# Second layer's attention pipeline: inverse root on ScalarE, a new order on every engine, values two pairs behind

## Chip, cores, metric

One Trainium2 chip, the same program on its 8 cores, each with a batch row of 512 tokens by 128 features; the cores exchange nothing. The metric is the device time of the slowest core in microseconds (us). PE is TensorE, PEld its weight loads, DVE VectorE, ACT ScalarE, POOL GpSimd, SP SyncE. Every engine works through its own queue in order; a `wait_ge` on a semaphore holds everything queued behind it.

## The reference

Two transformer layers, each with an attention and a feed-forward block inside `x = x + layernorm(block(layernorm(x)))`. The first has windowed attention with a latent branch and a ternary MLP, the last block is a mixture of 8 experts with top 2. The change is in the third block, causal attention of 16 heads of 64:

```python
q = _rmsnorm(q, q_norm_w)          # x / sqrt(mean(x*x) + 1e-6) * w
k = _rmsnorm(k, k_norm_w)
q = _rope(q, cos, sin)
k = _rope(k, cos, sin)
attn = jnp.einsum('bhtd,bhsd->bhts', q, k) * D ** (-0.5)
attn = jax.nn.softmax(jnp.where(causal, attn, -jnp.inf), axis=-1)
out = jnp.einsum('bhts,bhsd->bhtd', attn, v)
return jnp.einsum('bte,ce->btc', out.reshape(B, T, H * D), wo)
```

## The kernel before

Tokens lie in four tiles of 128. The third block works on eight pairs of heads in a software pipeline written out by hand: on PE, ACT, DVE and POOL a loop over a stage number `s` issues that engine's part for several pairs at once (`pair_at(s, k)` is pair s + k if it exists). A pair passes through these steps:

- `project(p, kind)`, PE: q, k and v (kinds 0, 1, 2) into PSUM, in banks 6, 0, 2 for the first three pairs and in bank 6 for all later ones, so each later projection waits for the tile before it to be read.
- `take_tile(p, a)`, ACT: copy of the q or k tile (L602) and its squares (L605). `cosines` (L1425) and `sum_squares` (L1433), DVE. `rotate(p, a)`, POOL: two sine products (L438, L439), the power -0.5 of the sums on 128x8 (L441), an add (L444), a multiply by the root (L449).
- `turn_part`, PE: transposes (L974); `high_part` (ACT, L609) and `low_part` (DVE, L1437) split them into two bf16 parts.
- `rows1(p, 0..2)`, PE: scores by rows in banks 4 and 5; `unit_max`, DVE (L1449); `turn_max1`, PE (L1034), and `copy_max1`, ACT (L621, tile `nmT`) turn the maxima.
- `columns(p, 0..2)`, PE: transposed scores less the maxima, in banks 0 to 3 by turns; `exponents`, ACT (L631 bf16, L632 f32 back into PSUM); `low_weights`, DVE (L1457).
- `high_values` and `low_values` (L613, L1441) split v. `values1(p, hh)`, PE: weights times v, in bank 4 + hh; `attention_rows`, DVE (L1465, L1466) divide.
- `turn_chunk(k)`, `take_chunk(k)` (L638), `output(k)`: transposes, copy and output projection of one pair's rows, placed by the table `OUT_AT`.

POOL also has `split_chunk` (L351), 12 weight chunks of the expert block less their high halves, placed by `SPLIT_AT`; SP loads chunk k behind split k - 2, and the chunks from 4 on wait for the last `turn_part`, since their place held the rotated tiles. The final block begins only when all are split. ACT evaluates functions out of a table set; four `ACT_TABLE_LOAD`s are placed by the compiler, one ahead of the first copy, of the first square root (L486), of the first exponent of this block (L631) and of the first Gelu (L685). All of PE's matmuls go through the helper at L694.

## Time and profile before

| | us |
|---|---|
| median of 3 runs | 323.48 (323.05 to 324.94) |
| the profiled execution | 322.21 |
| its span, slowest core (core 7) | 320.4 |
| busy: PE, DVE, ACT, POOL | 261.2, 202.9, 167.7, 181.1 |

The rows below come from core 7. In windows the number in brackets is the count of instructions, then come the granted TensorE clock as a share of 2.4 GHz, the share of busy DMA and GB/s. In timelines and groups the bracket or the last column is the idle time of the engine just before, and what ended it.

### The profile page before, as it was taken

How to read it: one execution, taken by the hardware profiler on the slowest of the kernel's cores; microseconds unless marked ns; L12 is line 12 of the kernel's file. 1: busy time of each engine (PE TensorE's matmuls, PEld its weight loads, DVE VectorE, ACT ScalarE, POOL GpSimd, SP SyncE). 2: the span in 40 equal slices, each digit the busy share in tenths (PEclk: the TensorE clock that was granted, in tenths of full speed). 3: DMA queues.
4: the chain of work that ended last, by engine and by line, in shares of the span. 5: the costliest groups of instructions: out<-in, count | busy, mean ns of one | idle time of the engine just before them, and what ended most of it. 6: DMA issues, size and time to landing. Idle time of an engine off the chain costs nothing.

```text
span 320.4 us, 6908 instructions; the slowest of 8 cores (317.4 to 320.4 us)
## 1 busy us (share of the span) xinstructions
PE 261.2 (82%) x2767; PEld 190.5 (59%) x2767; DVE 202.9 (63%) x476; ACT 167.7 (52%) x291; POOL 181.1 (57%) x162
## 2 busy tenths in 40 slices
PE   7799979997566475877978877788899989999980
PEld 2345647663235364545756655667755979999970
DVE  4666484385584547797898898562544865555555
ACT  1367944452122415977558584564503666666640
POOL 2333069800001999999999996666111465555551
PEclk9799999999697859999999999999999999999996
DMA  6999200150000400020120200354000000000001
GB/s 146 239 150 253 88 2 2 16 118 0 2 0 3 129 1 2 0 68 17 51 68 2 66 3 2 99 165 134 2 2 0 2 0 3 3 2 0 2 2 33
DMA packets 7039, 15.03 MB, mean 47 GB/s; under 512 B 1984, under 2 KB 4192, under 8 KB 6624
## 3 DMA queue, kind: packets, MB, share of 16 engines
q1 hardware_dynamic: 6288, 11.08, 11.9%
q0 software_dynamic: 288, 3.15, 6.0%
q10 hardware_dynamic: 432, 0.37, 0.7%
q8 instruction: 22, 0.36, 0.5%
q14 instruction: 9, 0.07, 0.1%
HBM read 17.48 MB, written 0.26 MB: 55 GB/s over the span
## 4 chain that ended last, share of the span: by engine, by line
PE 46%; POOL 20%; DVE 15%; ACT 8%; issue 7%; DMA 1%; POOLq 1%; DVEq 0%; ACTq 0%
PE ps L694 42%; POOL rinv L441 6%; POOL gu_b L449 3%; POOL gu_b L444 3%; POOL stage L438 3%; POOL stage L439 3%; POOL down_b L351 2%; DVE mxw L1449 1%; DVE bst L1182 1%; ACT ps L632 1%; DVE region L1457 1%; PE ps L1064 1%; DMA x<-in_x 1%; POOL region L469 1%; ACT region L631 1%
## 5 line engine op out<-in xcount | busy, mean ns | idle before, releaser
L694 PE MATMUL ps<-region 128*128 128x256 bf16 (+7 forms) x428 | 53.7, 288 | 5.3 <-DVE mxw L1449 3.8
L469 POOL TENSOR_TENSOR region<-stage,region 128x512 bf16<-128x512 f32 x32 | 37.0, 1163 | 31.9 <-ACT region L679 31.8
L694 PE MATMUL ps<-masks_b,ident_b 128*128 128x128 bf16 (+2 forms) x265 | 47.5, 288 | 3.3 <-ACT nmT L621 1.9
L694 PE MATMUL ps<-xh,gu_b 128*128 128x256 bf16 x384 | 46.6, 273 | 0.0
L1551 DVE TENSOR_TENSOR stage<-region,ps 128x256 f32<-128x256 f32 x64 | 26.2, 419 | 24.9 <-ACT region L685 24.8
L694 PEld LDWEIGHTS ps<-xh,gu_b 128*128 128x128 bf16 x384 | 36.4, 98 | 3.7
L694 PEld LDWEIGHTS ps<-region 64*128 64x128 bf16 (+3 forms) x428 | 24.9, 98 | 22.2 <-DVE mxw L1449 6.2
L694 PEld LDWEIGHTS ps<-masks_b,ident_b 128*128 128x128 bf16 x265 | 20.7, 98 | 25.0 <-issue 10.0
L631 ACT ACTIVATE region<-ps 128x1024 bf16<-128x1024 f32 (+1 forms) x24 | 21.2, 882 | 23.4 <-PE ps L694 22.9
L685 ACT ACTIVATE region<-ps 128x256 f32<-128x256 f32 x64 | 23.8, 384 | 18.0 <-PE ps L694 17.9
L1449 DVE TENSOR_REDUCE mxw<-ps 128x2 bf16<-128x1024 f32 (+3 forms) x32 | 25.7, 824 | 9.8 <-PE ps L694 9.7
L694 PE MATMUL ps<-wqkv_f,norm 128*128 128x128 f32 x192 | 29.9, 308 | 1.6 <-DVE gu_b L1425 0.8
L1457 DVE TENSOR_TENSOR region<-ps,region 128x1024 bf16<-128x1024 f32 (+1 forms) x24 | 24.9, 1041 | 7.6 <-ACT ps L632 7.6
L694 PEld LDWEIGHTS ps<-wqkv_f,norm 128*128 128x128 f32 x192 | 26.4, 215 | 3.6 <-DVE gu_b L1425 2.2
L694 PE MATMUL ps<-down_b,region 128*128 128x128 bf16 x384 | 26.5, 219 | 2.0 <-POOL region L469 2.0
L1260 DVE TENSOR_REDUCE mxb<-ps 128x2 bf16<-128x512 f32 (+1 forms) x28 | 18.2, 687 | 15.0 <-PE ps L694 14.7
L438 POOL TENSOR_TENSOR stage<-gu_b,csq 128x256 f32<-128x256 f32 x16 | 11.6, 727 | 27.1 <-ACT gu_b L602 27.1
L441 POOL TENSOR_TENSOR rinv<-ve,mhalf 128x8 f32<-128x8 f32 x16 | 26.4, 1652 | 0.4 <-DVE ve L1433 0.4
L694 PEld LDWEIGHTS ps<-down_b,region 128*128 128x128 bf16 x384 | 23.7, 98 | 3.6 <-POOL region L469 3.0
L974 PE MATMUL ps<-c_ident_f,gu_b 128*128 128x128 f32 x64 | 10.9, 296 | 14.6 <-POOL gu_b L449 12.1
L694 PE MATMUL ps<-vmem,region 128*128 128x65 bf16 x480 | 16.1, 193 | 7.4 <-ACT nmT L621 5.8
L679 ACT CAST region<-stage 128x512 bf16<-128x512 f32 x32 | 19.6, 613 | 3.4 <-DVE stage L1551 3.4
(198 smaller groups left out, 482.4 us busy)
## 6 DMA issues: line engine op xcount, KB each, us to landing
gu_b<-in_gu POOLq DMA_DIRECT2D x1, 2048.0 KB, 18.5
stage<-in_gu SPq DMA_DIRECT2D x4, 512.0 KB, 3.8
first_w<-in_gu SPq DMA_DIRECT2D x4, 512.0 KB, 4.7
wqkv_f<-in_wqkv SPq DMA_DIRECT2D x1, 1536.0 KB, 23.1
down_b<-in_down POOLq DMA_DIRECT2D x1, 1024.0 KB, 9.3
stage<-in_down SPq DMA_DIRECT2D x2, 512.0 KB, 4.1
first_w<-in_down SPq DMA_DIRECT2D x2, 512.0 KB, 5.4
first_w<-in_w SPq DMA_DIRECT2D x2, 256.0 KB, 4.8
```

Of the source, the lines that this page charges most:

```text
L438: pool.tensor_tensor(dst[:, :, :, 0:half], src[:, :, :, half:HD1], sines(0, half), ALU.mult)
L441: pool.tensor_tensor(rinv[:, a, :], ve1[:, a, :], mhalf, ALU.pow).then_inc(b_rinv, 1)
L469: pool.tensor_tensor(h1[:, n % 4, 1, :], h1f[:, n % 4, :], h1[:, n % 4, 0, :], ALU.subtract)\
L631: act.activation(dst, src, ACT.Exp, scale=SCALE1).then_inc(e1, 1)
L679: act.copy(h1[:, n % 4, 0, :], h1f[:, n % 4, :]).then_inc(h1_hi, 1)
L685: act.activation(gact[:, k % RING, :], ps[:, k % RING, 0:256], ACT.Gelu).then_inc(gelu_done, 1)
L694: return pe.matmul(o, l, r, start=start, stop=stop, skip_group_check=True)
L974: last = pe.transpose(ps[:, 7, t * P:(t + 1) * P], src, ident_f)
L1260: dve.tensor_reduce(mxb[:, g, qb, 2 * half:2 * half + nh], bank(n % 2).rearrange("p (h n) -> p h n", h=nh), X, ALU.max).then_inc(mx0_done, 1)
L1449: last = dve.tensor_reduce(mxw[:, p % 2, qb, :].rearrange("p (h d) -> p h d", h=2)[:, :, 0:1], ps[:, 4:6, col:col + (qb + 1) * P], X, ALU.max)
L1457: dve.tensor_tensor(q[:, 1], ps[:, slot1(i):slot1(i) + 2, 0:(b - a) // 2], q[:, 0], ALU.subtract)\
L1551: dve.tensor_tensor(h1f[:, n % 4, 256 * half:256 * half + 256], gact[:, k % RING, :], ps[:, k % RING, 256:512], ALU.mult).then_inc(h1_read ...
```

## The change

The inverse root goes from POOL's power to ACT, as exp(-0.5 ln(mean + eps)) in the new `root_unit`; the eps comes in as bias, so the ninth column of each square group (65 wide, set to eps) goes. POOL's `rotate` is split into `sine_part` and `rotate`, and its second half for k runs one loop round later. Four table loads are placed by hand. The loops of PE, ACT and DVE have a new order; `values1` of pair s - 2 stands at the head of stage s instead of that of s - 1 at its end, head 1 ahead of head 0, and the loop has one stage more. Output chunks and weight chunks get new places, with a table of their own for ACT (`TAKE_AT`). Left out below: names of semaphores, buffer widths.

```diff
@@ -56,8 +56,9 @@
...
 NU1 = len(ROW_UNITS)
-OUT_AT = {(5, 3): (0,), (6, 0): (1,), (6, 1): (2,), (6, 2): (3,), (6, 3): (4,), (7, 0): (5,), (7, 3): (6,), (8, 3): (7,)}
-SPLIT_AT = {-1: 1, 0: 1, 1: 1, 2: 1, 5: 2, 6: 3, 7: 3}
+OUT_AT = {(6, 0): (0,), (6, 1): (1,), (6, 2): (2,), (6, 3): (3,), (6, 4): (4,), (7, 2): (5,), (9, 4): (6, 7)}
+TAKE_AT = {(6, 0): (0,), (6, 1): (1,), (6, 2): (2, 3), (7, 0): (4,), (7, 2): (5,), (8, 0): (6, 7)}
+SPLIT_AT = {1: 1, 2: 1, 3: 1, 4: 1}
@@ -417,16 +414,13 @@
...
             pool.memset(v1[:, :, :, 0, HD1:HD1 + 1], 1.0)
-            pool.wait_ge(quantized, 2)
-            for a in range(2):
-                pool.memset(sq[a][:, :, HD1:HD1 + 1], RMS_EPS)
...
-            def rotate(p, a):
+            def sine_part(p, a):
@@ -437,8 +431,10 @@
...
-                pool.wait_ge(b_red, n + 1)
-                pool.tensor_tensor(rinv[:, a, :], ve1[:, a, :], mhalf, ALU.pow).then_inc(b_rinv, 1)
+            def rotate(p, a):
+                n = 2 * p + a
@@ -451,13 +447,17 @@
...
             chunk = 0
-            for s in range(-FILL, PAIRS + 1):
-                for p in pair_at(s, 3):
-                    rotate(p, 0)
-                    rotate(p, 1)
+            for s in range(-FILL, PAIRS - 2):
+                rest, new = pair_at(s, 2), pair_at(s, 3)
...
                     chunk += 1
+                for p in rest:
+                    rotate(p, 1)
+                for p in new:
+                    sine_part(p, 0)
+                    rotate(p, 0)
+                    sine_part(p, 1)
@@ -486,6 +486,7 @@
...
+            act.preload_act_table_set("natural_log_exp_and_others")
@@ -580,6 +581,7 @@
...
             act.copy(mixT, bank(4)).then_inc(mixT_ready, 1)
+            act.preload_act_table_set("sqrt_and_others")
@@ -592,17 +594,32 @@
...
+            act.preload_act_table_set("natural_log_exp_and_others")
...
-            def take_tile(p, a):
+            def copy_tile(p, a):
...
                 act.copy(qraw[a], bank(tile_bank(p, a))).then_inc(b_copied, 1)
+            def square_tile(p, a):
+                n = 2 * p + a
+                act.wait_ge(pj, 3 * p + a + 1)
...
                     act.wait_ge(b_red, n - 1)
-                act.activation(sq[a][:, :, 0:HD1], bank(tile_bank(p, a)).rearrange("p (k d) -> p k d", d=HD1), ACT.Square, scale=float(HD1 ** -0.5)).then_inc(b_sq, 1)
+                act.activation(sq[a], bank(tile_bank(p, a)), ACT.Square, scale=float(HD1 ** -0.5)).then_inc(b_sq, 1)
+            def root_unit(p, a):
+                n = 2 * p + a
+                act.wait_ge(b_red, n + 1)
+                act.activation(ve1[:, a, :], ve1[:, a, :], ACT.Ln, bias=eps_rms[:, 0:1]).then_inc(b_ln, 1)
+                act.wait_ge(b_ln, n + 1)
+                if n >= 2:
+                    act.wait_ge(b_zn, n - 1)
+                act.activation(rinv[:, a, :], ve1[:, a, :], ACT.Exp, scale=-0.5).then_inc(b_rinv, 1)
@@ -637,40 +654,48 @@
                     act.wait_ge(out_ps, k - 2)
                 act.copy(aoT[k % 3], bank(6)).then_inc(aoT_ready, 1)
 
-            def take_beside(s, part):
-                for k in OUT_AT.get((s, part), ()):
+            def take_beside(p, part):
+                for k in TAKE_AT.get((p, part), ()):
                     take_chunk(k)
 
-            for s in range(-FILL, PAIRS + 1):
-                now, rows, turn, new = (pair_at(s, k) for k in (0, 1, 2, 3))
+            for s in range(-FILL - 1, PAIRS):
+                now, rows, turn, new, ahead = (pair_at(s, k) for k in range(5))
                 for p in now:
-                    exponents(p, 0)
-                    take_beside(s, 0)
-                for p in new:
-                    take_tile(p, 0)
+                    take_beside(p, 1)
+                    exponents(p, 1)
                 for p in turn:
                     high_part(p, 0)
+                for p in new:
+                    square_tile(p, 1)
+                    copy_tile(p, 1)
                 for p in now:
-                    exponents(p, 1)
-                    take_beside(s, 1)
+                    take_beside(p, 2)
+                    exponents(p, 2)
                 for p in new:
-                    take_tile(p, 1)
+                    root_unit(p, 0)
+                for p in rows:
+                    copy_max1(p)
+                for p in new:
+                    high_values(p)
                 for p in turn:
                     high_part(p, 1)
-                for p in now:
-                    exponents(p, 2)
-                    take_beside(s, 2)
                 for p in new:
-                    high_values(p)
+                    root_unit(p, 1)
                 for p in rows:
-                    copy_max1(p)
-                take_beside(s, 3)
+                    take_beside(p, 0)
+                    exponents(p, 0)
+                for p in ahead:
+                    copy_tile(p, 0)
+                    square_tile(p, 0)
+            take_beside(PAIRS, 0)
 
             act.wait_ge(xmT_ps, 1)
             act.copy(xmT, bank(7))
             act.copy(xh[:, 0, :], bank(7)).then_inc(xh_hi, 1)
             act.wait_ge(lg_max, 1)
             act.activation(pr[:, :, :], pr[:, :, :], ACT.Exp).then_inc(lg_exp, 1)
+            act.preload_act_table_set("gelu_and_others")
 
             def high_h1(n):
                 act.wait_ge(h1_ready, 2 * n + 2)
@@ -1006,7 +1031,7 @@
...
-            def rows1(p, u, s):
+            def rows1(p, u):
@@ -1014,8 +1039,8 @@
...
                         pe.wait_ge(nm_ready, p)
-                    if before(s, -1):
-                        pe.wait_ge(ao_done, 2 * before(s, -1))
+                    if p > 2:
+                        pe.wait_ge(ao_done, 2 * (p - 2))
@@ -1034,16 +1059,17 @@
...
-            def values1(p, hh, s):
-                if hh == 0:
+            def values1(p, hh):
+                if hh:
...
                         pe.wait_ge(v1_ones, 1)
-                    if before(s, 2):
-                        pe.wait_ge(nm_ready, before(s, 2))
+                    pe.wait_ge(mx1_done, NU1 * min(p + 3, PAIRS))
+                else:
+                    pe.wait_ge(nm_ready, min(p + 3, PAIRS))
                 if p:
-                    pe.wait_ge(ao_done, 2 * p - 1 + hh)
+                    pe.wait_ge(ao_done, 2 * p - hh)
@@ -1081,39 +1107,41 @@
                     turn_chunk(k)
 
             pe.wait_ge(sel_set, 1)
-            for s in range(-FILL, PAIRS + 1):
-                last, now, rows, turn, new = (pair_at(s, k) for k in (-1, 0, 1, 2, 3))
+            for s in range(-FILL, PAIRS + 2):
+                last, now, rows, turn, new = (pair_at(s, k) for k in (-2, 0, 1, 2, 3))
+                for p in now:
+                    turn_max1(p)
+                for p in last:
+                    values1(p, 1)
+                for p in turn:
+                    project(p, 2)
+                for p in rows:
+                    turn_part(p, 1)
+                for p in last:
+                    values1(p, 0)
+                chunk_beside(s, 0)
                 for p in now:
                     columns(p, 0)
-                    chunk_beside(s, 0)
+                    chunk_beside(s, 1)
                 for p in rows:
-                    rows1(p, 0, s)
+                    rows1(p, 0)
                 for p in new:
                     project(p, 0)
+                for p in now:
+                    columns(p, 1)
+                    chunk_beside(s, 2)
+                for p in rows:
+                    rows1(p, 1)
+                    chunk_beside(s, 3)
                 for p in turn:
                     turn_part(p, 0)
-                for p in rows:
-                    rows1(p, 1, s)
-                for p in now:
-                    columns(p, 1)
-                    chunk_beside(s, 1)
                 for p in new:
                     project(p, 1)
                 for p in rows:
-                    rows1(p, 2, s)
-                for p in turn:
-                    turn_part(p, 1)
+                    rows1(p, 2)
                 for p in now:
                     columns(p, 2)
-                    chunk_beside(s, 2)
-                for p in new:
-                    project(p, 2)
-                for p in rows:
-                    turn_max1(p)
-                for p in last:
-                    values1(p, 0, s)
-                    values1(p, 1, s)
-                chunk_beside(s, 3)
+                chunk_beside(s, 4)
             output(PAIRS - 1).then_inc(y_ps, 1)
 
 
@@ -1419,6 +1447,7 @@
...
                 n = 2 * p + a
+                dve.wait_ge(b_copied, n + 1)
@@ -1430,7 +1459,7 @@
...
                     dve.wait_ge(b_rinv, n - 1)
-                dve.tensor_reduce(ve1[:, a, :], sq[a], X, ALU.add).then_inc(b_red, 1)
+                dve.tensor_reduce(ve1[:, a, :], sq[a].rearrange("p (k d) -> p k d", d=HD1), X, ALU.add).then_inc(b_red, 1)
@@ -1460,43 +1489,42 @@
             def attention_rows(p, hh):
 
                 h = 2 * p + hh
-                dve.wait_ge(pv1, h + 1)
+                dve.wait_ge(pv1, 2 * p + 2 - hh)
                 src = ps[:, 4 + hh, 0:260].rearrange("p (t d) -> p t d", t=T)
                 step(dve.reciprocal(r1[:, hh, :], src[:, :, HD1]))
                 dve.tensor_tensor(ao[:, :, h * HD1:(h + 1) * HD1], src[:, :, 0:HD1],
                                   r1[:, hh, :].unsqueeze(2).to_broadcast([P, T, HD1]), ALU.mult).then_inc(ao_done, 1)
 
-            for s in range(-FILL, PAIRS + 1):
-                last, now, rows, turn, new = (pair_at(s, k) for k in (-1, 0, 1, 2, 3))
-                for p in rows:
-                    unit_max(p, 0)
-                for p in now:
-                    low_weights(p, 0)
-                for p in new:
-                    cosines(p, 0)
-                for p in rows:
-                    unit_max(p, 1)
-                for p in new:
-                    sum_squares(p, 0)
-                for p in turn:
-                    low_part(p, 0)
-                for p in new:
-                    cosines(p, 1)
-                for p in rows:
-                    unit_max(p, 2)
-                for p in now:
-                    low_weights(p, 1)
+            for s in range(-FILL - 1, PAIRS + 1):
+                last, now, rows, turn, new, ahead = (pair_at(s, k) for k in range(-1, 5))
                 for p in new:
                     sum_squares(p, 1)
-                for p in turn:
-                    low_part(p, 1)
-                for p in new:
-                    low_values(p)
                 for p in now:
                     low_weights(p, 2)
                 for p in last:
+                    attention_rows(p, 1)
                     attention_rows(p, 0)
-                    attention_rows(p, 1)
+                for p in new:
+                    low_values(p)
+                for p in turn:
+                    low_part(p, 1)
+                    unit_max(p, 0)
+                for p in rows:
+                    low_weights(p, 0)
+                for p in ahead:
+                    cosines(p, 0)
+                for p in turn:
+                    unit_max(p, 1)
+                for p in ahead:
+                    sum_squares(p, 0)
+                for p in turn:
+                    unit_max(p, 2)
+                for p in new:
+                    low_part(p, 0)
+                for p in ahead:
+                    cosines(p, 1)
+                for p in rows:
+                    low_weights(p, 1)
 
 
             add_block(7, 2)
```

## Rows read from the trace of the kernel before

**Rows 1.** Windows of the loop: stretch, length, then busy time of each engine, clock, DMA.

```profile
100.57:128.04 27.47, 18.91 (x108) 16.58 (x109) 14.71 (x23) 11.04 (x21) 23.89 (x23) 0.70 0.14 39
128.04:139.55 11.51, 9.39 (x92) 6.42 (x93) 9.23 (x13) 10.37 (x15) 11.35 (x12) 1.00 0.04 5
139.55:154.22 14.67, 11.12 (x152) 8.29 (x153) 12.25 (x19) 9.23 (x14) 14.51 (x13) 1.00 0.23 67
...
167.50:180.77 13.27, 11.02 (x159) 8.28 (x156) 11.38 (x19) 9.12 (x14) 13.03 (x13) 1.00 0.14 41
...
221.34:236.09 14.75, 12.83 (x207) 10.65 (x205) 5.29 (x12) 7.15 (x10) 2.94 (x2) 1.00 0.06 20
236.09:320.40 84.31, 74.14 (x817) 63.54 (x815) 49.44 (x159) 42.55 (x100) 40.35 (x35) 0.97 0.02 4
```

**Rows 2.** Waits of 100 to 155 us: who waited for whom, total, times, longest.

```profile
PE ps L974 <- POOL gu_b L449: 10.4, 6, 3.2
```

**Rows 3.** GpSimd's groups of 103 to 197 us: shapes, count, busy us, mean ns, idle.

```profile
L441 POOL TENSOR_TENSOR rinv<-ve,mhalf 128x8 f32<-128x8 f32 x16 | 26.4, 1649 | 0.4 <-DVE ve L1433 0.4
L444 POOL TENSOR_TENSOR gu_b<-gu_b,stage 128x512 f32<-128x512 f32 x16 | 20.3, 1267 | 0.0
L449 POOL TENSOR_TENSOR gu_b<-gu_b,rinv 128x512 f32<-128x512 f32 x16 | 16.7, 1042 | 1.3
L438 POOL TENSOR_TENSOR stage<-gu_b,csq 128x256 f32<-128x256 f32 x16 | 11.6, 725 | 26.6 <-ACT gu_b L602 26.6
```

**Rows 4.** TensorE's timeline in one stage: start, us, instruction, idle before it.

```profile
172.69 1.16 PE L694 MATMUL ps<-wqkv_f,norm 128*128 128x128 f32 x8 [0.27 <-DVE gu_b L1425]
...
175.18 0.63 PE L974 MATMUL ps<-c_ident_f,gu_b 128*128 128x128 f32 x4 [0.78 <-DVE region L1437]
...
178.92 2.00 PE L694 MATMUL ps<-vmem,region 128*128 128x65 bf16 x60 [1.16 <-ACT nmT L621]
180.77 0.27 PE L694 MATMUL ps<-masks_b,ident_b 128*128 128x128 bf16 x2
...
181.85 0.38 PE L694 MATMUL ps<-region 64*128 64x512 bf16 x2
```

**Rows 5.** GpSimd's timeline: first and last of the eight expert chunks.

```profile
201.32 2.12 POOL L351 TENSOR_TENSOR gu_b<-stage,gu_b 128x1024 bf16<-128x1024 f32 x1 [3.76 <-PE ps L974]
...
224.39 2.13 POOL L351 TENSOR_TENSOR gu_b<-first_w,gu_b 128x1024 bf16<-128x1024 f32 x1 [2.23 <-DMA first_w<-in_gu]
```

**Rows 6.** ScalarE's groups of the whole span.

```profile
L631 ACT ACTIVATE region<-ps 128x1024 bf16<-128x1024 f32 x16 | 16.4, 1024 | 22.7 <-PE ps L694 22.7
...
L486 ACT ACTIVATE ve<-mv,eps_ln 128x4 f32<-128x4 f32 x4 | 1.2, 297 | 11.3 <-DVE mv L1185 11.3
...
L531 ACT ACTIVATE gz<-gz 128x16 f32<-128x16 f32 x1 | 0.2, 216 | 3.0 <-DVE gz L1363 3.0
```

**Rows 7.** ScalarE's timeline: the input copy and two table loads.

```profile
99.89 0.59 ACT L481 COPY norm<-ps 128x512 f32<-128x512 f32 x1 [1.78 <-PE ps L705]
...
128.00 1.28 ACT L631 ACT_TABLE_LOAD   x1
...
247.02 1.28 ACT L685 ACT_TABLE_LOAD   x1
```

**Rows 8.** Windows of two stretches of the fill, columns as in rows 1.

```profile
107.00:109.00 2.00, 0.32 (x3) 0.13 (x2) 0.38 (x1) 1.09 (x2) 1.92 (x2) 1.00 0.65 213
111.00:113.00 2.00, 0.44 (x3) 0.15 (x1) 0.33 (x1) 1.09 (x2) 2.00 (x2) 0.50 0.00 0
```

**Rows 9.** VectorE's timeline in one stage.

```profile
163.38 1.21 DVE L1457 TENSOR_TENSOR region<-ps,region 128x1024 bf16<-128x1024 f32 x1
164.51 0.68 DVE L1433 TENSOR_REDUCE ve<-first_w 128x8 f32<-128x520 f32 x1
165.11 0.68 DVE L1437 TENSOR_TENSOR region<-ps,region 128x512 bf16<-128x512 f32 x1
...
180.38 0.42 DVE L1466 TENSOR_TENSOR region<-ps,r 128x256 f32<-128x256 f32 x1
```

More of the change, by code:

```diff
@@ L101, in build @@
         bdmask = c["small"][:, 8:8 + 2 * LD].rearrange("p (c d) -> p c d", c=2)
-        mhalf = sb("mhalf", [P, 2 * T])[:, :]
+        mhalf = sb("mhalf", [P, T])[:, :]
         onesf = sb("onesf", [P, P])
@@ L180, in build @@
         rot2 = [stage[:, 0, 512 * a:512 * a + 512] for a in range(2)]
-        sq = [first_w[:, 1024 + 520 * a:1544 + 520 * a].rearrange("p (k d) -> p k d", d=HD1 + 1) for a in range(2)]
+        sq = [first_w[:, 1024 + 512 * a:1536 + 512 * a] for a in range(2)]
         v1 = vmem[:, :].bitcast(BF16).rearrange("p (t h k d) -> p t h k d", t=T, h=H, k=2)
@@ L276, in slot1 @@
             return 2 * (i % 2)
-        def before(s, ahead):
-            return min(max(s + ahead, 0), PAIRS)
         def staged_chunk(k):
```

4 lines of the change are left out of this document (2 added, 2 removed).

## The prediction

> **What bounds the kernel now.** I cut the span into stretches first [rows 1]: the rewritten loop runs from 100.57 us, when the layer's input is there, to 236.09, when the first statistics of its output start. Marks inside it are the starts of `columns(s, 0)` on TensorE. The loop has two regimes.
>
> The fill (100.57 to 128.04) and the two stages behind it (11.51 and 14.67 us) belong to GpSimd: it is busy 23.89 us of the fill and 14.51 of 14.67. TensorE's transposes of the scaled q and k wait 10.4 us for GpSimd's last multiply there [rows 2]. A unit (one of 16 q or k tiles) costs GpSimd two sine products, a power, an add and a multiply [rows 3], 5.4 us added up and 5.33 from unit to unit, since records overlap slightly. The power alone, on 8 columns, is 1.65.
>
> From 154.22 on, three stages last 13.3 each (one stands in the rows) though GpSimd is ahead (a pair without a chunk is 10.7). No engine is full: in 167.50 to 180.77 VectorE is busy 11.38, TensorE 11.02, ScalarE 9.12 [rows 1]. The time goes into hand-overs: TensorE stands 0.27 us before a projection, 0.78 before the second transposes (for `low_part`) and 1.16 before the values (for `copy_max1`) [rows 4], while ScalarE's exponents of the next pair wait for the values to clear out of TensorE's queue. So this is a ring of three in-order queues, two stages long in regime, and order is what it is made of.
>
> **The change, part by part.**
>
> *Power off GpSimd.* It removes 16 x 1.65 = 26.4 us from GpSimd [rows 3]. A unit then costs 5.33 - 1.62 = 3.7 (0.68 + 0.69 + 1.34 + 1.0), a pair 7.4, with a split chunk of 2.13 [rows 5] 9.5. ScalarE gains per unit an `Ln` with a bias operand and an `Exp`, both 8 columns wide, with a wait between. The nearest rows are the root with bias (0.297) and the gate's exponent on 16 columns (0.216) [rows 6]: 0.5 a unit. From above, two 512-column copies (0.59 each [rows 7]) bound it at 1.2, from below the two small records overlapped, 0.4. Per stage ScalarE is 3.7 (four 1024-column exponents at 0.93) + 1.0 + 8 x 0.48 = 8.6 now; with roots 9.6, at worst 11.0. It stays under VectorE, below, so I charge nothing in regime. The new wait lets GpSimd stand some 2.5 us at its multiply (the exponent of the root is queued behind two exponent pieces). Queued behind it are the other sine product and the chunk; TensorE wants the result a stage later, so that is covered. VectorE sums 512 instead of 520 columns: 0.01, nothing.
>
> *Table loads.* There are four of 1.28 before and four after. Three keep their places (start, before the square root, behind the router's exponent at 247.02); the one at 128.00 moves to about 98.1, where ScalarE idles 1.8 us [rows 7]. That one delayed the first exponents by about 0.2 (columns done about 129.1, exponent at 129.34): nothing. The Trainium skill (page "ScalarE: Activation LUTs", section "What ACT_TABLE_LOAD costs") budgets 2.66 us for every switch, with a drain; by that the moved load would also be hidden except for some 0.9 us at the layer's input. The trace shows the next activation at 248.32, 1.30 after that load's start, and that decides.
>
> *Fill.* GpSimd's first product is free at 107.1 instead of 109.3 (no power: 103.4 + 1.37 + 1.34 + 1.0), the second at 110.9 instead of 114.6. Behind it I follow the queues: transposes 0.5, high part 0.6, `rows1(0,0)` 0.4, maximum 1.2, then copy, square and cosines of the next tile 1.8 (they now stand ahead of the second maximum), maximum 1.2, rows 0.35, maximum 0.6, with hops: `turn_max1(0)` at 117.9, and after projection and transposes (1.8) `columns(0,0)` at 119.7. That is at full TensorE clock. In the trace TensorE's granted clock is full (2.4 GHz) at 107 to 109, after the projections, and 0.50 (1.2 GHz) in 111 to 113 after TensorE stood waiting for GpSimd [rows 8]. At half clock the same path is 2.4 longer, 122.1. The new fill leaves TensorE idle less, but not never. I take the middle, 120.9: **7.1 us gained**, bounds 5.9 and 8.3.
>
> *Stages in regime.* Costs from start to next start: VectorE's 512-column operations 0.60, 1024-column ones 1.13 to 1.15 [rows 9]. A stage has nine of the first (5.4), three of the second (3.4), the middle maximum 1.2 and two attention rows, each a short reciprocal and 0.42 less overlap, 1.1: **11.1**. TensorE: `columns` 1.1 (180.77 to 181.85), 1.3 and 0.75, rows 0.43 + 0.6 + 0.35, three projections 2.95, two transposes 1.0, `turn_max1` 0.3, values 1.85 [rows 4]: 10.6. I laid the new order out by hand, time zero at `turn_max1(s)`. TensorE: values of head 1 to 1.2, projection of v to 2.2, transposes 2.7, values of head 0 3.6, `columns(s,0)` 4.7, rows 5.1, projection 6.1, `columns(s,1)` 7.4, rows 8.0, transposes 8.5. ScalarE: exponents 4.7 to 6.6, copy and square 7.5. VectorE: attention rows 3.4 to 4.5, low values 5.1, low part 5.7, maximum 6.8, low weights 8.0, cosines 8.6, middle maximum 9.8, sum of squares 10.4. TensorE then projects at 8.7 (0.2 idle), takes rows at 9.9 to 10.25 (0.2 idle) and the last columns to 11.0; VectorE's third maximum waits 0.08 for the rows, ends at 11.1, and the next `turn_max1` starts at **11.2**. The other rings close shorter: out of the values through attention rows, maxima and back is 10.8. So the values' wait for `copy_max1` is gone, since that copy now comes 1.3 us ahead of need; next late is VectorE itself.
>
> Stage by stage: C0 to C1 has neither values nor attention rows (VectorE 10.0) 10.1; C1 to C2 takes values in 11.9; three at 11.2; C5 to C6 has no new pair but a chain columns, exponents, weights, maxima 10.0. C6 to C7 holds four output chunks (projection 1.0 and transposes 0.5 each) beside columns, rows and the values of pair 5, with `take_chunk` in between: 13.1. The end has two pairs of values, exponents of pair 7, and three chunks whose copies nothing covers: 15.15, against 14.75 now, because values two pairs behind come after everything else. Sum 93.85 against 108.05 [rows 1]: **14.2 gained**.
>
> *Behind the loop.* 84.31 us stay. The weight chunks must be split before the final norm: eight from 201.32, the last at 224.39 [rows 5], 25.2 us. They now start when the last transposes are done, about 185.1, and end at 210.5; the norm's statistics come at 218.6. Cover of 8 us; if it went, each further microsecond of the loop's gain would be lost here.
>
> Sum: 7.1 + 14.2 = 21.3. The profiled execution took 322.2 (span 320.4 and 1.8 around it), 1.3 below the median of 323.5. So 300.9 beside the profile, **302.1** as a median.
>
> **Rivals.**
> *A: the queues couple worse than my layout.* Three places have under 0.2 us to spare (rows behind the attention rows, the projection behind low values, low weights behind the exponents). If each regime stage loses half of today's idle, 1.1 us, over seven stages: 302 + 7.7 = 310. For it: today's stage loses 2.2 us in just this way. Against: VectorE's and the rings' sums leave 0.4.
> *B: only GpSimd's relief counts*, and the regime stays at 13.27 (12.1 without values). Then the loop gives 2.0 + 0.2 + 3 x 2.07 + about 3.4 less: 314.
> *C: the set changes at every root.* If `Ln` and `Exp` drew a load each, ScalarE would gain 2 x 2 x 1.28 = 5.1 a stage and be the bound at 14.7: 4.6 + 2.8 + 3 x 3.5 = 17.9 in the stages, 5 in the fill: 325, slower than now; it passes 323.5 from about 1.2 us a load on. Against it: the diff places four loads by hand, at four places outside the loop. The skill's same page (section "Table sets: the hidden batching unit") has exponent and logarithm together in one set, so it counts no load here; with its 2.66 a switch the case would be worse still.
> *D: more than forecast.* Full clock through the fill (1.2) and an end as short as today's or shorter, with a period of 11.1: 296 to 298, until the split chunks bind.
> *E: nothing moves*, because another wait of like size takes each place: 323.
>
> **How the numbers follow.** The forecast's own range is 297.5 to 306: the fill's bounds are +-1.2, the period 11.1 to 11.6 over seven stages, the chunks and the end +-1.5. Chances: forecast 0.60, A 0.20, B 0.08, C 0.03, D 0.06, E 0.03. To leave out no more than 2 in 10 the range takes in A and part of D: 297 to 312. A difference of 0.5% is about what a measurement of this kernel can tell from none. Faster by that: all but C and E, and a remainder, 0.95; same 0.02; slower 0.03.
>
> **What would show it.** Right: no power rows on GpSimd and two 8-column activations of together about 0.5 per unit; `columns(0,0)` between 119.7 and 122.1; distances of about 11.2 between the first columns of stages 2 to 5 with VectorE busy over 95% of them; no wait of the values for `nmT`; the last split chunk ahead of the final norm. Wrong: the distances near 12.3 with TensorE or VectorE waiting for exponents, or ScalarE busy at 11 or more; a clock at half far beyond 111; an output tail longer than 15 us. The largest single risk is that a queue order which closes at 11.2 on paper closes at more on the chip.

## The result, and the profile after

The changed kernel takes **300.63 us** (median), the kernel before 323.48; the ratio is 0.9297, interval 0.9265 to 0.9329. Forecast: 302.1, range 297 to 312. One of the five executions took 320.8 us, with the four cores of one die at a granted clock of 0.85; ratios leave such executions out. The profiled execution has a span of 298.9 us against 320.4, 21.5 less: 20.1 inside the loop and 1.5 before its first projection. That start scatters over the cores anyway (97.4 to 100.6 us before, 97.5 to 99.4 after), so the 1.5 isn't the change's.

Nor is 20.1 all of its gain, as the profiled core is the slowest of eight. From the first projection to the first statistics of the output it takes 135.5 to 135.8 us on the eight cores before and 115.4 on this core after, but 113.6 on 10 of the 16 core records that two profiled executions of the changed kernel hold: 22.0 less, close to what the medians say (22.9, and 22.4 when both kernels ran again).

The page after: busy times, and the chain that ended last.

```profile
PE 259.7 (87%) x2767; PEld 190.6 (64%) x2767; DVE 201.8 (68%) x476; ACT 173.0 (58%) x323; POOL 155.3 (52%) x144
...
PE 45%; DVE 30%; ACT 10%; issue 8%; POOL 4%; DMA 1%; POOLq 0%; DVEq 0%; ACTq 0%
```

GpSimd, 20% of that chain before, is 4% of it now. The windows that answer to [rows 1], cut at the same marks (the loop's first projection, the starts of the first columns of pairs 0, 1, 2 and so on, the output's first statistics); behind the length stand busy time and instructions of PE, PEld, DVE, ACT and POOL, then granted clock, DMA share and GB/s:

```profile
99.11:119.26 20.15, 16.76 (x108) 14.80 (x109) 13.54 (x21) 12.26 (x29) 16.63 (x19) 0.76 0.20 54
119.26:129.51 10.25, 8.96 (x94) 6.35 (x92) 9.61 (x14) 9.72 (x19) 9.14 (x11) 1.00 0.00 0
129.51:140.69 11.18, 10.70 (x154) 8.26 (x152) 11.08 (x17) 10.65 (x21) 10.32 (x11) 1.00 0.16 50
140.69:151.92 11.23, 10.87 (x158) 8.30 (x155) 11.15 (x19) 9.72 (x19) 9.40 (x10) 1.00 0.15 49
...
174.39:185.74 11.35, 9.69 (x139) 6.89 (x135) 9.53 (x17) 6.81 (x11) 3.80 (x4) 0.85 0.00 1
185.74:198.92 13.18, 12.81 (x170) 9.99 (x168) 7.70 (x11) 8.24 (x12) 8.13 (x5) 1.00 0.50 144
198.92:214.54 15.62, 13.06 (x211) 10.60 (x208) 5.99 (x14) 6.46 (x9) 7.78 (x4) 1.00 0.28 84
214.54:298.90 84.36, 74.14 (x817) 63.56 (x815) 49.58 (x159) 42.62 (x100) 40.33 (x35) 0.96 0.02 5
```

The fill went from 27.47 to 20.15. From the second pair on a stage lasts 11.2 (three alike, one shown) instead of 13.27 to 14.67, with VectorE busy 11.15 of 11.23. What follows the loop is unchanged. VectorE's timeline in one such stage, against [rows 9] (start, duration, line, operation, count):

```profile
154.04 1.22 DVE L1478 TENSOR_REDUCE mxw<-ps 128x2 bf16<-128x1024 f32 x1
155.24 1.23 DVE L1486 TENSOR_TENSOR region<-ps,region 128x1024 bf16<-128x1024 f32 x1
156.38 0.68 DVE L1454 TENSOR_TENSOR gu_b<-ps,csq 128x512 f32<-128x512 f32 x1
156.98 1.29 DVE L1478 TENSOR_REDUCE mxw<-ps 128x2 bf16<-128x768 f32 x2
158.17 0.68 DVE L1462 TENSOR_REDUCE ve<-first_w 128x8 f32<-128x512 f32 x1
158.86 0.70 DVE L1478 TENSOR_REDUCE mxw<-ps 128x2 bf16<-128x512 f32 x1
159.47 0.68 DVE L1466 TENSOR_TENSOR region<-ps,region 128x512 bf16<-128x512 f32 x1
160.06 0.68 DVE L1454 TENSOR_TENSOR gu_b<-ps,csq 128x512 f32<-128x512 f32 x1
```

No row has idle time in brackets, but brackets stand only above 0.15 us. Two starts come late by less: 155.24 is 1.20 behind the start before it, and 158.86 is 0.69 behind; run 7 below shows the same two steps in 1.13 and 0.59. VectorE waits there a little, first for the exponents (ScalarE's end at 155.21), then for TensorE's row scores (run 6 makes that second wait visible). The root on ScalarE, from its timeline in the same stage:

```profile
160.53 0.28 ACT L618 ACTIVATE ve<-ve,eps_rms 128x8 f32<-128x8 f32 x1
160.84 0.21 ACT L622 ACTIVATE rinv<-ve 128x8 f32<-128x8 f32 x1
160.96 0.58 ACT L638 ACTIVATE nmT<-ps 128x512 bf16<-128x512 bf16 x1
```

GpSimd's multiply behind it, from GpSimd's timeline:

```profile
161.18 1.04 POOL L445 TENSOR_TENSOR gu_b<-gu_b,rinv 128x512 f32<-128x512 f32 x1 [1.68 <-issue]
```

From the logarithm's start to the next activation it is 0.43 us, for 1.65 of power on GpSimd [rows 3].

### The profile page after: what moved, and what is told of

The parts are those of the page before. It is cut to its first block, busy times and chain, and to the rows that moved or that the text cites. A ratio compares the mean times of both kernels' runs of the same rounds, so it can differ in the third digit from the quotient of the medians.

```text
span 298.9 us, 6958 instructions; the slowest of 8 cores (295.5 to 298.9 us)
## 1 busy us (share of the span) xinstructions
PE 259.7 (87%) x2767; PEld 190.6 (64%) x2767; DVE 201.8 (68%) x476; ACT 173.0 (58%) x323; POOL 155.3 (52%) x144
## 4 chain that ended last, share of the span: by engine, by line
PE 45%; DVE 30%; ACT 10%; issue 8%; POOL 4%; DMA 1%; POOLq 0%; DVEq 0%; ACTq 0%
PE ps L719 40%; DVE mxw L1478 5%; DVE region L1486 5%; DVE bst L1210 2%; DVE ve L1462 2%; DVE gu_b L1454 2%; DMA x<-in_x 1%; ACT ps L649 1%; DVE region L1466 1%; POOL region L469 1%; DVE vmem L1470 1%; DVE x L1244 1%; ACT region L648 1%; POOL rstd L353 1%; PE ps L730 1%
## 5 line engine op out<-in xcount | busy, mean ns | idle before, releaser
L719 PEld LDWEIGHTS ps<-region 64*128 64x128 bf16 (+3 forms) x428 | 25.1, 98 | 21.4 <-DVE mxw L1478 4.0
L1288 DVE TENSOR_REDUCE mxb<-ps 128x2 bf16<-128x512 f32 (+1 forms) x28 | 18.2, 687 | 15.0 <-PE ps L719 14.7
L432 POOL TENSOR_TENSOR stage<-gu_b,csq 128x256 f32<-128x256 f32 x16 | 11.6, 724 | 26.7 <-ACT gu_b L605 26.7
L704 ACT CAST region<-stage 128x512 bf16<-128x512 f32 x32 | 19.6, 613 | 3.5 <-DVE stage L1579 3.5
L649 ACT ACTIVATE ps<-ps 128x1024 f32<-128x1024 f32 (+1 forms) x24 | 21.2, 883 | 0.0
L440 POOL TENSOR_TENSOR gu_b<-gu_b,stage 128x512 f32<-128x512 f32 x16 | 20.3, 1267 | 0.9
L445 POOL TENSOR_TENSOR gu_b<-gu_b,rinv 128x512 f32<-128x512 f32 x16 | 16.7, 1042 | 7.4 <-issue 5.0
```

Of the source, the lines that this page charges most:

```text
L440: pool.tensor_tensor(rot1[a], rot1[a], rot2[a], ALU.add).then_inc(b_z, 1)
L445: pool.tensor_tensor(zn[p % 2][a].rearrange("p (k d) -> p k d", d=HD1), rot1[a].rearrange("p (k d) -> p k d", d=HD1), rinv[:, a, :].unsque ...
L649: act.activation(src, src, ACT.Exp, scale=SCALE1).then_inc(e1, 1)
L704: act.copy(h1[:, n % 4, 0, :], h1f[:, n % 4, :]).then_inc(h1_hi, 1)
L719: return pe.matmul(o, l, r, start=start, stop=stop, skip_group_check=True)
L1288: dve.tensor_reduce(mxb[:, g, qb, 2 * half:2 * half + nh], bank(n % 2).rearrange("p (h n) -> p h n", h=nh), X, ALU.max).then_inc(mx0_done, 1)
```

## The experiments

Three questions: what does each half of the change bring; does the order need the hand-placed table loads and the second pair of delay; and what holds a stage at 11.23. Times of runs 1 to 5 are set against the kernel before (323.1 us beside runs 1, 2, 3 and 5, 322.8 beside run 4). The small effects are read against the changed kernel run again (300.36). It ran beside v's cut of run 6, and beside runs 7 and 8, where the kernel before took 322.72; the cuts of q's and k's sums and run 9 were timed at another time, where that took 322.76. The surer measure is the stage's length, which repeats within 0.04 us over stages and cores.

**1. The new order, with the power left on GpSimd.**

```diff
             def rotate(p, a):
...
+                pool.wait_ge(b_red, n + 1)
+                pool.tensor_tensor(rinv[:, a, :], ve1[:, a, :], mhalf, ALU.pow).then_inc(b_rinv, 1)
...
-                for p in new:
-                    root_unit(p, 0)
```

> The new order with the power put back on GpSimd (the eps of 1e-6 is left out of the root here). My theory: GpSimd again needs 5.33 us a unit and 2.13 a chunk, 12 units x 5.33 + 4 x 2.13 = 72.5 us from the fourth unit to the sixteenth, so the transposes of the last pair come about 13 us later than in the changed kernel and so does the end: 313 to 315 us, with TensorE waiting for GpSimd's multiply in every stage. Rival, that the new order alone is the gain and GpSimd costs only the fill: about 307.5.

317.1 us, ratio 0.9811 (0.9789 to 0.9834). A stage:

```profile
157.62:170.35 12.73, 11.01 (x156) 8.31 (x153) 11.24 (x19) 8.92 (x15) 12.57 (x12) 1.00 0.12 32
```

GpSimd is busy 12.57 of 12.73: it is the bound, as a pair with a chunk costs it 5.33 + 5.33 + 2.1 = 12.8. Its rows start without a gap: the same multiply begins at 158.15 and at 170.89, 12.74 later. TensorE waits for VectorE's cosines (1.36 us at one projection in a stage), not for the multiply, as I had written. The order alone brings 2%. It is 2 us short of what I expected of it. Most of that lies ahead of the last transposes, which come 98.5 us behind the first projection on six cores, for 83.3 in the changed kernel, 15.2 later where I had 13; why isn't shown.

**2. The old order, with the root on ScalarE** and its four table loads placed by hand; values one pair behind, as before.

```diff
-                pool.tensor_tensor(rinv[:, a, :], ve1[:, a, :], mhalf, ALU.pow).then_inc(b_rinv, 1)
...
+                    take_tile(p, 1)
+                    root_unit(p, 0)
...
+                    copy_max1(p)
+                    root_unit(p, 1)
```

> The kernel before with only the root moved to ScalarE (with the four hand-placed table loads). My theory: the fill gets about 7 us shorter and the stage that GpSimd bound (14.67) falls to the ring's 13.3, but the regime stays at 13.3 a stage: 315 to 316 us. Rival, that the root's move alone is most of the gain: 308 or less. Rival, that the added activations lengthen the old ring, where ScalarE's copy of the maxima is on the chain: 318 or more.

314.83 us, 0.9736 (0.9714 to 0.9759). The stage, by the window from values to values:

```profile
157.12:170.39 13.27, 11.03 (x153) 8.29 (x154) 11.37 (x19) 9.90 (x19) 9.48 (x10) 1.00 0.14 42
```

TensorE's timeline where it begins:

```profile
157.12 2.01 PE L707 MATMUL ps<-vmem,region 128*128 128x65 bf16 x60 [1.15 <-ACT nmT L629]
```

It is the 13.27 of before with the same wait of the values for the row maxima [rows 4]. All that this kernel gains lies ahead of the first values, which come 43.5 us behind the first projection on six cores, for 51.8 before. Alone the halves bring about 6 and 8 us, together 23. In a full stage each takes away one of two bounds that lie close to each other (GpSimd with a weight chunk at 12.7, the old order at 13.3), and only without both does a stage reach 11.2.

**3. The new order, values one pair behind instead of two.**

```diff
-                last, now, rows, turn, new = (pair_at(s, k) for k in (-2, 0, 1, 2, 3))
+                last, now, rows, turn, new = (pair_at(s, k) for k in (-1, 0, 1, 2, 3))
```

> The changed kernel with the values one pair behind instead of two, everything else in the new order. My theory: the values then wait for the last low weights, which VectorE reaches 3.6 us after the last rows; the ring values, projection, columns, rows, VectorE's queue and weights closes at about 14.0 a stage, 2.8 more than 11.2, in five stages, less 2 us of a shorter end: 312 to 316 us. Rival, that the distance of two is not needed and order does it: 299 to 301.

334.86 us, 1.0351 (1.0313 to 1.0389): slower than before, and a miss of mine by 20 us. TensorE's timeline in a full stage:

```profile
163.44 1.83 PE L719 MATMUL ps<-vmem,region 128*128 128x65 bf16 x30 [3.11 <-DVE region L1486]
```

VectorE's, at the two attention rows:

```profile
165.31 0.18 DVE L1494 RECIPROCAL r<-ps 128x4 f32<-128x4 f32 x1 [1.93 <-PE ps L719]
...
169.50 0.18 DVE L1494 RECIPROCAL r<-ps 128x4 f32<-128x4 f32 x1 [3.55 <-PE ps L719]
```

Windows around the pause, the granted clock third from the end:

```profile
160.00:162.00 2.00, 0.33 (x4) 0.15 (x4) 2.00 (x3) 1.82 (x5) 0.50 (x1) 1.00 0.00 0
162.00:164.00 2.00, 0.56 (x11) 0.56 (x12) 1.38 (x3) 0.00 (x0) 2.00 (x4) 0.57 0.00 0
164.00:166.00 2.00, 2.00 (x28) 2.00 (x26) 0.61 (x2) 0.00 (x0) 2.00 (x2) 0.50 0.00 0
```

That the values would wait for the last low weights I had expected, at 14.0 a stage (14.4 in run 4, where the clock stays up). Two things I had left out. VectorE's next items, the attention rows, need those values, so the two engines take turns. And in TensorE's pause of 3.1 us the granted clock falls from 1.00 to 0.50 (2.4 to 1.2 GHz), so what follows it takes nearly twice as long (values 1.83 for 1.08). The stage is 17.06 us.

**4. The same, with ten clock-keeping products in that pause.**

```diff
+                    if s < PAIRS - 2:
+                        pe.wait_ge(b_t1, 2 * (s + 2) + 2)
+                        keep_clock_up(10, 6, ident_b, masks_b[:, 0:512])
                     values1(p, 1)
```

> The kernel of the values one pair behind (334.9 us), with 10 clock-keeping products on TensorE in its first five full stages, in the 3.1 us that it waits there for the low weights. It tells how much of that kernel's 17.06 us stage is the lower clock and how much the order. Theory: with the clock at 1.00 the values, the projection of v, the transposes and the values again (5.86 us at the lower clock in that kernel) take 3.4 us, and a stage 14.6 us: 321 to 326 us in all. The rest of the distance to 11.23 is VectorE, which waits in its queue for the values of both heads, with the next pair's low parts and maxima behind. Rival (the clock costs nothing, since VectorE is what is late): 16.5 us and more, over 330 us.

322.64 us, 1.0007 (0.9986 to 1.0029), as expected: 12 us less for 50 products whose results nobody reads. A full stage's window:

```profile
131.68:146.09 14.41, 13.15 (x164) 9.15 (x164) 11.36 (x19) 9.72 (x18) 9.46 (x10) 1.00 0.12 38
```

So of the 5.8 us by which the one-pair stage is longer than the two-pair one, 2.65 are the clock and 3.2 the turns (VectorE still waits 1.19 and 1.69 for the two values in a stage). Two pairs of delay are worth 34 us in this order, of which 12 are the lower clock. Without the second pair the rest of the change gains nothing.

**5. The changed kernel without its four hand-placed table loads.**

```diff
-            act.preload_act_table_set("natural_log_exp_and_others")
...
-            act.preload_act_table_set("sqrt_and_others")
```

> The changed kernel without the four hand-placed table loads, so that the compiler places them: the program then holds 35 loads, one before nearly every logarithm and exponential of the root. By the price that the prediction gave its third rival (5.1 us of loads a stage on ScalarE, which then binds at 14.7): 320 to 326 us, about the time of the kernel before or above. Rival, that ScalarE's slack and the a stage of distance to GpSimd hide most of it: 303 to 308.

336.88 us, 1.043 (1.0411 to 1.0448). ScalarE's timeline at one root:

```profile
156.27 1.28 ACT L615 ACT_TABLE_LOAD   x1
157.56 0.30 ACT L615 ACTIVATE ve<-ve,eps_rms 128x8 f32<-128x8 f32 x1
157.88 1.28 ACT L619 ACT_TABLE_LOAD   x1
159.18 0.21 ACT L619 ACTIVATE rinv<-ve 128x8 f32<-128x8 f32 x1
159.29 0.58 ACT L635 ACTIVATE nmT<-ps 128x512 bf16<-128x512 bf16 x1
```

The compiler's own placement puts a load ahead of every logarithm and every exponent behind one, 35 in all for 4. My rival C was thus real, four lines of code away, and priced too low (325). A full stage:

```profile
159.93:175.22 15.29, 12.28 (x152) 9.46 (x152) 11.27 (x18) 14.82 (x23) 9.43 (x10) 0.89 0.11 35
```

ScalarE is busy 14.82, which is what C had (14.7); the stage is 15.3 to 15.7 on this core. More of the miss lies where I had charged little or nothing. The fill is 28.3 for 20.2 (8.2 more, 5 priced), the two stages behind it 11.6 longer (7.4 priced), the sixth 3.2 longer (nothing priced). The loads hold up ScalarE's copies: between 100 and 230 us TensorE waits 9.6 us for the copy of the row maxima and 12.6 for VectorE's cosines, and its clock falls in the pauses (0.64 from 169 to 171 us). The four lines were taken out together, so no run prices one of them. The Trainium skill (page "ScalarE: Activation LUTs", section "Table sets: the hidden batching unit") counts one load for a logarithm followed by an exponent, as one set holds both. The trace agrees only where that set is named by hand. Its 2.66 us for a switch (section "What ACT_TABLE_LOAD costs") doesn't show: the logarithm starts 1.29 us after its load does.

**6. Work taken off VectorE, in three places.** My prediction had named VectorE as what is late in a stage. The first run cuts v's low part, the other two each one of the two sums of squares, by 0.4 to 0.5 us, so that part of v's precision is left out, and q or k is divided by the root of a part of its squares (the second fence shows q's; k's has `a == 1`):

```diff
-                dve.tensor_tensor(v1[:, :, 2 * p:2 * p + 2, 1, 0:HD1], heads_of(bank(tile_bank(p, 2))),
+                dve.tensor_tensor(v1[:, :, 2 * p:2 * p + 2, 1, 0:4], heads_of(bank(tile_bank(p, 2)))[:, :, :, 0:4],
```

```diff
+                part = sq[a].rearrange("p (k d) -> p k d", d=HD1)
+                dve.tensor_reduce(ve1[:, a, :], part[:, :, 0:4] if a == 0 else part, X, ALU.add).then_inc(b_red, 1)
```

> The changed kernel with VectorE's low part of v cut from 512 to 32 elements a partition (4 of 64 columns of a head); the rest of the low part is zeros, so that part of v's precision is left out of the output. VectorE loses about 0.5 us in each of the eight stages that holds this operation (0.684 us for 512 elements in the changed kernel). Theory (in a full stage VectorE bounds: busy 11.15 of 11.23 us, while TensorE is busy 10.87): the five full stages shorten by what TensorE leaves, 0.3 to 0.5 us each, and the stages that fill are bound elsewhere: -1.5 to -2.5 us against the changed kernel of the same call. Rival (TensorE and the loops of waits through it set the stage, and VectorE is merely busy beside them): 0 to -0.5 us.

> The changed kernel with VectorE's sum of squares of q's tile alone cut to 4 of 64 columns (its root is then that of a part of the squares, which is left out of what q is divided by). VectorE loses about 0.46 us in a stage, as it did where v's low part was cut, but at another place: between low weights and the third row maxima, behind which TensorE starts the values. New theory (a full stage's 11.23 us is a loop of three engines: TensorE's values to columns of part 0, 1.9 us of ScalarE's exponents, then 4.3 us of VectorE from the low weights to the last row maxima; VectorE's own work is another loop of 11.05): the stage shortens by 0.35 to 0.46 us, to 10.78 to 10.9 us. Rival (VectorE's own work bounds, or a loop without VectorE): the two cuts of one size do the same, and as v's low part changed nothing the stage stays 11.2 us. Time against the changed kernel (300.4 us): theory -1.5 to -3, rival 0; the sixth stage's granted clock may add or take 1.

> The changed kernel with VectorE's sum of squares of k's tile alone cut to 4 of 64 columns: the same 0.46 us off VectorE, ahead of the low weights of part 2, where the new theory has room. Theory: the full stage stays 11.23 us to 0.05; VectorE shows idle time at its wait for the exponents instead. The fill may win up to 1 us, where a unit's sum stands in its chain. Time 299.5 to 300.8 us. Rival (any work off VectorE counts): stage 10.8 us.

They are compared with the changed kernel run again:

> The changed kernel unaltered, on the same chip and in the same rounds as its variants below, which are compared with it. 300 to 301.5 us.

302.04, 300.6 and 302.06 us, against 300.36. The window of a full stage with v's cut:

```profile
152.53:163.76 11.23, 10.76 (x154) 8.27 (x152) 10.77 (x19) 9.71 (x19) 9.39 (x10) 1.00 0.16 48
```

and with q's sum cut:

```profile
152.02:163.25 11.23, 10.87 (x154) 8.31 (x152) 10.65 (x19) 9.72 (x19) 9.41 (x10) 1.00 0.17 48
```

VectorE is busy 0.4 to 0.5 less (0.4 in the third, too), and the stage is 11.23 in all three. VectorE does not hold it, though it is busy 99% of it in the changed kernel. (That two of the three are 1.7 us slower has its cause in the sixth stage; the last section has it.) With the second of these runs my next theory fell as well, which had the sum of q between the low weights and the last maxima in the loop. What came in its place on VectorE, in its timeline, was a wait of the last maximum for TensorE:

```profile
159.20 0.17 DVE L1463 TENSOR_REDUCE ve<-first_w 128x8 f32<-128x32 f32 x1
159.88 0.70 DVE L1479 TENSOR_REDUCE mxw<-ps 128x2 bf16<-128x512 f32 x1 [0.51 <-PE ps L719]
```

**7. Work added to VectorE:** each sum of squares made twice.

```diff
+                dve.tensor_reduce(ve_x[:, a, :], sq[a].rearrange("p (k d) -> p k d", d=HD1), X, ALU.add)
```

> The changed kernel with each of VectorE's sums of squares made twice, the second copy into an unused place: 0.676 us more for each of 16, 1.35 us in a stage. Theory (VectorE bounds the full stages; in the fill the sum stands in the chain of a unit): 1.35 us in each of the four to five full stages, and part of it in the fill's: +7 to +10 us against the changed kernel of the same call. Rival (TensorE bounds): the first 0.3 us of a stage are free and the time then follows VectorE, or less: under +4 us.

309.17 us, 8.8 above the changed kernel; a full stage's window, VectorE busy 12.17 of 12.24:

```profile
145.48:157.72 12.24, 10.96 (x154) 8.31 (x152) 12.17 (x21) 10.01 (x19) 9.40 (x10) 1.00 0.15 46
```

Two sums add 1.2 us (0.6 from start to start), the stage grew by 1.01. So VectorE's own round is 12.24 - 1.2 = 11.04, and something else, longer by 0.19, holds 11.23. VectorE's timeline bears it out:

```profile
149.12 1.22 DVE L1480 TENSOR_REDUCE mxw<-ps 128x2 bf16<-128x1024 f32 x1
150.25 1.21 DVE L1488 TENSOR_TENSOR region<-ps,region 128x1024 bf16<-128x1024 f32 x1
...
153.77 0.67 DVE L1464 TENSOR_REDUCE ve<-first_w 128x8 f32<-128x512 f32 x1
154.36 0.68 DVE L1480 TENSOR_REDUCE mxw<-ps 128x2 bf16<-128x512 f32 x1
```

From the first maximum to the low weights it takes 1.13 and from the sum to the last maximum 0.59, where the changed kernel has 1.20 and 0.69. These two small waits are 0.17 of the 0.19, and the busy share (99% in both kernels) does not tell the one that VectorE holds from the one that it doesn't.

**8. More clock-keeping products:** 22 and 16 for 8 at two places ahead of the loop, and 5 in TensorE's pause of the sixth stage. Nothing is left out.

```diff
-            keep_clock_up(8, 6, ident_b, masks_b[:, 0:512])
+            keep_clock_up(22, 6, ident_b, masks_b[:, 0:512])
...
+                if s == PAIRS - 3:
+                    pe.wait_ge(v1_lo, PAIRS)
+                    keep_clock_up(5, 6, ident_b, masks_b[:, 0:512])
```

> The changed kernel with more of its own clock-keeping products on TensorE, into a bank that nobody reads there: 22 for 8 ahead of the transposes that open the attention loop, 16 for 8 ahead of the transposes of the second layer's block before, and 5 new ones in the sixth stage of the attention, where TensorE waited 1.24 us for the row maxima and the granted clock then fell to 0.56. Theory (the extra 1.3 us of the sixth stage, against what I had predicted, is mostly the lower clock; the projections of the fill at 0.50 lengthen its chain): the sixth stage loses 0.6 to 0.9 us, the fill 1 to 3 us, together -2 to -4 us against the changed kernel of the same call. Rival (the fill is set by the chain through ScalarE, VectorE and GpSimd, and the sixth stage by VectorE's backlog): 0 to -0.7 us. It may also cost something, where the extra products stand in the way of the transposes: up to +1 us.

299.67 us against 300.36: 0.2% better, which can't be told from none, where I had 2 to 4 us. In the sixth stage there was nothing to win: on all eight cores of both profiled executions the clock stayed up there. From the first projection to the first values it takes 36.7 to 37.0 us on five cores and 37.7 on three; in the changed kernel, run beside it, 37.7 on six and 38.3 to 38.4 on two.

**9. The same, and q's sum behind the last maxima** instead of ahead of them, on VectorE.

```diff
-                for p in ahead:
-                    sum_squares(p, 0)
                 for p in turn:
                     unit_max(p, 2)
+                for p in ahead:
+                    sum_squares(p, 0)
```

> The changed kernel with the extra clock-keeping products of the version before (299.7 us), and on VectorE the sum of squares of q's tile behind the third row maxima instead of ahead of them. Nothing is left out. Theory: the loop of three engines shortens by the sum's 0.6 us to 10.6 us, and VectorE's own work of 11.05 us bounds: the full stage goes from 11.23 to 11.05 to 11.12 us, in all -0.5 to -1 us against 299.7 us. ScalarE takes the sum 1.6 us after it is ready now, so the later sum costs nothing. Rival (something else holds 11.23): no change, and in the fill the later sum could cost up to 0.6 us for each of three pairs.

302.94 us, 3.3 above run 8 (2.9 by the ratios to the kernel before, 0.9392 and 0.9303, since the two were not timed together), where I expected a gain. The stage is 11.82, longer by the sum's own 0.59. VectorE's timeline on core 1:

```profile
160.54 0.70 DVE L1481 TENSOR_REDUCE mxw<-ps 128x2 bf16<-128x512 f32 x1 [0.59 <-PE ps L719]
161.15 0.67 DVE L1465 TENSOR_REDUCE ve<-first_w 128x8 f32<-128x512 f32 x1
161.74 0.68 DVE L1469 TENSOR_TENSOR region<-ps,region 128x512 bf16<-128x512 f32 x1
162.34 0.68 DVE L1457 TENSOR_TENSOR gu_b<-ps,csq 128x512 f32<-128x512 f32 x1
```

TensorE's projection of v on the same core:

```profile
163.07 1.16 PE L719 MATMUL ps<-wqkv_f,norm 128*128 128x128 f32 x8 [0.46 <-DVE gu_b L1457]
```

This is the miss that settled it. The last maximum still starts when TensorE's row scores are there; the sum now delays low part and cosines, and TensorE's projection of v waits for the cosines. The loop that holds 11.23, then, with starts from the changed kernel (the first leg reaches into the next stage): projection of v, transposes, values, first columns, 160.80 to 164.50 = 3.70; ScalarE's exponents 1.97; VectorE's low weights and cosines, 155.24 to 157.12 = 1.88; TensorE's projection of k and row scores 1.74; VectorE's last maximum, low part and cosines, 158.86 to 160.80 = 1.94. TensorE reaches the same point by another way in the same time: last maximum, transposes of the maxima, values of head 1. Low values, attention rows and k's sum are not in this loop, and q's sum lies beside the leg of 1.74: the three cuts changed nothing there, and the one sum put into it cost its full 0.59. I read the legs from hand-overs without a gap. The five runs bear them out, but none shortened a leg, so TensorE's and ScalarE's shares in the loop are read and not tested.

## Why the prediction was right, and where not

**Fill**: 20.3 predicted, bounds 19.1 to 21.5, 20.15 measured on the profiled core, 19.6 on 10 of the 16 core records of the changed kernel and 20.2 to 20.7 on the other six. GpSimd's units start at 101.93, 105.77 and 109.60, 3.83 apart for 3.7. The clock is 1.00 in 107 to 111 and 0.50 in 113 to 115; the middle between the two was a guess, and that it came within 0.2 on this core is in part luck.

**Root on ScalarE**: 0.5 a unit predicted, 0.52 to 0.56 measured from the logarithm's start to the exponent's end; ScalarE 9.6 a stage predicted, 9.72 measured. GpSimd waits 1.68 at its multiply for 2.5 predicted, and nobody waits for that.

**Table loads**: four, the moved one at 96.66, with the next copy idle 0.48 behind it. Nothing lost, as predicted.

**Full stages**: 11.2 predicted, 11.23 measured. The layout by hand was right, down to TensorE's idle time before the projection of k (0.2, measured 0.18) and the last maximum's wait for the rows (0.08, measured 0.10). My reading of it, "next late is VectorE itself" and "the other rings close shorter", was not. VectorE's own round is 11.04 for 11.1, and the loop over three engines 11.23. The time doesn't show the difference; runs 6, 7 and 9 do.

**Stage C1 to C2**: 11.9 predicted, 11.18 measured. I had added the first values to it as a price of their own; the loop simply takes its normal length.

**C5 to C6**, the one term that missed clearly: 10.0 predicted, 11.35 measured on the profiled core, 10.1 on one that stayed at full clock (core 5, 174.05 to 184.16). TensorE's timeline there:

```profile
180.19 0.29 PE L719 MATMUL ps<-region 64*128 64x256 bf16 x2 [1.24 <-DVE mxw L1478]
...
182.31 1.73 PE L719 MATMUL ps<-vmem,region 128*128 128x65 bf16 x30
```

Windows of the same stretch:

```profile
178.00:180.00 2.00, 0.95 (x12) 0.61 (x8) 2.00 (x3) 2.00 (x3) 0.00 (x0) 1.00 0.00 0
180.00:182.00 2.00, 1.81 (x16) 0.97 (x17) 1.29 (x3) 0.04 (x1) 0.00 (x0) 0.58 0.00 0
182.00:184.00 2.00, 2.00 (x35) 2.00 (x36) 1.86 (x3) 1.60 (x3) 0.00 (x0) 0.56 0.00 0
```

TensorE pauses 1.24 us for the row maxima, on all eight cores. On this one alone its clock then falls, to 0.56: from head 0's values of one pair to the next it is 10.88 us here and 9.64 on the seven others. The lower clock thus costs 1.24, by chance as much as the pause. I had charged the clock to the fill and not to the stages that drain.

**The end**: 15.15 predicted, 15.62 measured; a tail over 15 stood among my signs of being wrong, next to a forecast of 15.15, so it was no sign. **Cover behind the loop**: the last chunk is split by 209.2 and the norm's statistics start at 218.44; predicted were 210.5 and 218.6. On the profiled core the loop's gain was 20.1 for 21.3 predicted: the misses in the stages add up to +1.4, the fill gave 0.2 more. On the cores whose clock stayed up it was 22.0. Between the profiled executions the time fell by 21.4, near the forecast only because this core's loop also began 1.5 earlier, which I had not claimed. The median came out 1.5 below the forecast because I had added the 1.3 us by which the profiled execution before lay under its median; after, the two are 0.2 apart (300.79 and 300.63). The mechanism was right, but that the total came out this close owes something to luck.

**Rivals.** B fell: run 2 is what B describes, at 314.8 for 314. A fell, since no full stage lost half of the old idle time. C is true of the kernel without its four lines, at 336.9 for 325. D and E fell with the time.

## What to carry to other kernels

An engine that is busy 99% of a stage need not be what holds it. In a pipeline of in-order queues, follow the hand-overs without a gap once round, then test the loop from both sides. Cutting work from the busy engine shows whether it holds the stage; here it did not. Putting work on it can mislead, as it may become the bound only then; moving a piece of work into the loop shows where the loop passes. Halves of a change that each remove one of two close bounds are worth less alone (6 and 8 us here) than together (23). A longer delay between producer and consumer is worth the waits that it covers, and more where the waiting engine's clock falls in its pauses: 34 us here, 12 of them the clock.

## What the runs showed of the hardware

TensorE's granted clock turned small pauses into larger losses. In this kernel's sixth stage TensorE pauses 0.43 and then 1.24 us on all 16 core records of the two profiled executions of the changed kernel, and the lower clock followed on 1. With v's low part cut, two pauses there merged into one of 1.55, as less work on VectorE let TensorE begin the last piece sooner, and 6 of 8 cores fell. TensorE's timeline on one of them:

```profile
181.72 0.28 PE L719 MATMUL ps<-region 64*128 64x256 bf16 x2 [1.55 <-DVE mxw L1478]
...
183.25 1.72 PE L719 MATMUL ps<-vmem,region 128*128 128x65 bf16 x30
```

That is where most of the 1.7 us went by which run 6's first kernel, with less work, is slower than the changed one: on its core 1 head 0's values of that stage come 10.66 us after the pair's before, for 9.64, and the next stage is 13.25 for 12.72, 1.5 in all. With k's sum cut the pauses are 0.35 and 1.41 and it was 4 of 8; with q's cut they are 0.43 and 1.24 as before and it was none. With five products in the pause, none. In the kernel with values one pair behind, ten products a stage gave back 12 us. And the four lines that choose ScalarE's table sets are worth 36 us here, against 23 for the whole change.
